# Attention in 128 steps: the outputs of four tiles back stand between the two parts of a tile's scores, and the transposes of two tiles back close the step

### What does this kernel compute?

```python
q = jnp.einsum('nd,hdk->hnk', node_matrix, Wqs)
k = jnp.einsum('nd,hdk->hnk', node_matrix, Wks)
v = jnp.einsum('nd,hdk->hnk', node_matrix, Wvs)
scores = jnp.einsum('hqk,hmk->hqm', q, k) * kd ** (-0.5)
scores = scores + IDENTITY_BIAS * eye - MASK_VAL * (1.0 - adj)
att = jax.nn.softmax(scores, axis=-1)
return jnp.einsum('hqm,hmk,hko->qo', att, v, Wo)
```

### What does the change do?

In a step, PE's order was scores of chunks 0 and 1, transposes of tile t - 2, scores of chunks 2 and 3, (in the first three steps, values), products of tile t - 4. It becomes scores 0 and 1, products of tile t - 4, scores 2 and 3, transposes of tile t - 2, (values). The other engines' programs, all operations and all waits stay as they are.

```diff
             for t in range(STEPS):
                 row_scores(t, range(0, 2))
+                if t >= LAG:
+                    row_products(t - LAG)
+                row_scores(t, range(2, NCH))
                 if t >= 2:
                     row_turned(t - 2)
-                row_scores(t, range(2, NCH))
                 for v in values_beside(t):
                     values(v)
-                if t >= LAG:
-                    row_products(t - LAG)
             for t in range(STEPS - 2, STEPS):
                 row_products(t - 2)
                 row_turned(t)
```

### What did one profiled run look like?

The page is one execution under the profiler, slowest core; times in us unless marked ns, Lnnn a source line. Parts: engine busy times, 40 slices in busy tenths (PEclk is TensorE's granted clock), DMA queues, the critical chain, the costliest instruction groups (busy, mean ns, idle before and its releaser), DMA issues.

```text
span 1099.1 us, 28681 instructions
## 1 busy us (share of the span) xinstructions
PE 1037.1 (94%) x11302; PEld 678.1 (62%) x11302; DVE 856.5 (78%) x2798; ACT 732.6 (67%) x834; POOL 363.6 (33%) x289
## 2 busy tenths in 40 slices
PE   6989999897989989999999999999999999879998
PEld 3546667563544436777777777777777777765443
DVE  6556666653675559999999999999999999687777
ACT  4566465445554468999999999999899999444000
POOL 1200000000000025666666666666666665300000
PEclk9999999998999999999999999999999999999999
DMA  4098989740002617788998789988889878600000
GB/s 177 20 247 188 212 183 204 128 111 1 1 1 108 242 34 138 144 153 158 140 170 154 144 168 141 161 150 155 163 145 158 152 149 155 151 1 1 25 27 27
DMA packets 372694, 136.93 MB, mean 125 GB/s; under 512 B 357560, under 2 KB 363344, under 8 KB 370256
## 3 DMA queue, kind: packets, MB, share of 16 engines
q1 hardware_dynamic: 372560, 135.09, 61.4%
HBM read 36.48 MB, written 10.49 MB: 43 GB/s over the span
## 4 chain that ended last, share of the span: by engine, by line
PE 53%; issue 8%; DVE 7%; ACT 2%; DMA 0%; POOL 0%; DVEq 0%; POOLq 0%
PE banks L683 13%; PE banks L456 12%; PE banks L668 9%; PE banks L655 8%; PE banks L654 8%; DVE arena L1313 2%; PE banks L724 1%; DVE RMX L1303 1%; PE banks L462 1%; ACT arena L914 1%; DVE X L1395 1%; DVE arena L1288 1%; PE banks L659 1%; PE banks L477 1%; DMA arena<-arena 0%
## 5 line engine op out<-in xcount | busy, mean ns | idle before, releaser
L1303 DVE CUSTOM_DVE_ANT_0 arena<-banks,MASK 128x512 f32<-128x512 f32 x512 | 333.9, 686 | 26.5 <-issue 22.4
L456 PE MATMUL banks<-arena 128*128 128x512 f16 (+3 forms) x1584 | 311.9, 349 | 10.0 <-DVE arena L1288 4.9
L430 POOL TENSOR_TENSOR arena<-arena 128x1024 f16<-128x1024 f32 (+1 forms) x128 | 289.5, 2262 | 72.9 <-ACT arena L922 72.9
L914 ACT ACTIVATE arena<-arena,RNEG 128x2048 f32<-128x2048 f32 x128 | 256.6, 2005 | 44.6 <-DVE RNEG L1309 44.6
L456 PEld LDWEIGHTS banks<-arena 128*128 128x128 f16 x1584 | 141.4, 98 | 167.9 <-DVE arena L1288 9.2
L683 PEld LDWEIGHTS banks<-arena 128*128 128x128 f16 x6144 | 196.0, 98 | 28.6 <-issue 2.3
L683 PE MATMUL banks<-arena 128*128 128x64 f16 x6144 | 200.9, 193 | 2.8 <-DMA arena<-arena 2.0
L654 PE MATMUL banks<-arena 128*128 128x512 f16 x512 | 194.2, 379 | 0.0
L655 PE MATMUL banks<-arena 128*128 128x512 f16 x512 | 194.0, 379 | 0.0
L1313 DVE TENSOR_TENSOR arena<-banks,arena 128x1024 f16<-128x1024 f32 (+1 forms) x128 | 146.9, 1148 | 7.1 <-ACT arena L931 7.1
L668 PEld LDWEIGHTS banks<-identf,arena 128*128 128x128 f32 x960 | 103.4, 141 | 58.2 <-issue 57.8
(11 more groups left out here) (147 smaller groups left out, 911.8 us busy)
## 6 DMA issues: line engine op xcount, KB each, us to landing
arena<-adj SPq DMA_DIRECT2D x16, 1024.0 KB, 6.9
qk_scratch<-arena SPq DMA_DIRECT2D x16, 512.0 KB, 3.6
arena<-qk_scratch SPq DMA_DIRECT2D x48, 128.0 KB, 3.1
arena<-arena SPq DMA_TRANSPOSE x288, 3.4
arena<-qk_scratch SPq DMA_DIRECT2D x16, 256.0 KB, 4.0
arena<-w_ffn SPq DMA_DIRECT2D x1, 2056.0 KB, 7.7
X<-x SPq DMA_DIRECT2D x2, 1024.0 KB, 7.3
y<-X SPq DMA_DIRECT2D x16, 128.0 KB, 1.7
```

The costliest lines, as they stand in the source:

```text
L430: nc.gpsimd.tensor_tensor(PNl[t % 3][:, cols], PF[t % 3][:, cols], PNh[t % 3][:, cols], ALU.subtract).then_inc(row_low, 1)
L456: last = pe.matmul(ps, left(a, k), right(b, k), start=(n == 1), stop=(n == 3 * KD), skip_group_check=True)
L914: act.activation(PF[t % 3], PF[t % 3], ACT.Exp, bias=RNEG[:, t % 4:t % 4 + 1], accum_out=RSUMS[:, t % 8:t % 8 + 1]).then_inc(row_exp, 1)
L1303: dve.tensor_tensor_reduce(out=PF[t % 3][:, cols], in0=PS[n][:, :], in1=MASK[:, i, cols], scale=1.0, scalar=-3e38, op0=ALU.add, op1=ALU.ma ...
```

### What were the times without the change?

| | |
|---|---|
| median of 3 runs | 1098.99 us (1098.57 to 1100.27) |
| the profiled execution | 1100.87 us, its span 1099.1 us, granted clock 0.990 |
| PE busy | 1037.1 us, 94% of the span |
| DVE busy | 856.5 us, 78% |
| ACT busy | 732.6 us, 67% |
| GpSimd busy | 363.6 us, 33% |
| transfers, queue 1 | 61.4% of 16 engines' span |
| scores, L654 and L655, 128x512 | 379 ns each, x1024 |
| products, L683, 128x64 | 193 ns each, x6144 |
| PE's transposes, L668 | 277 ns each, x960 |
| masked maxima, L1303 | 686 ns each, x512 |
| exponential, L914 | 2005 ns each, x128 |
| high part, L922 | 896 ns each, x128 |
| turned high part, L931 | 953 ns each, x128 |
| turned low part, L1313 | 1148 ns each, x128 |
| low part on GpSimd, L430 | 2262 ns each, x128 |

### Faster or slower?

The edit cost 1.9% of the run time.

The changed kernel takes 1120.37 us, the median of 4 runs (1116.23 to 1123.84), against 1098.94 us (1098.57 to 1100.27) for the kernel before in the same comparison: ratio 1.0188, 95% interval 1.0167 to 1.0210, so 1.9% or 21.4 us slower. The profiled execution is the shortest of the four: 1116.23 us, its span 1114.4 us, granted clock 0.994 (before: 0.990). The clock is not what changed.

What follows compares the result with a forecast made beforehand. It took PE's wait on DVE for the transposes' banks to close the nearly full step: 26 us at most gained, about 0.15 of 0.2 us a step given back, leaving 6 us: 1093 us, range 1075 to 1112.

Steps and rivals of the forecast that it cites:

- What bounds the step before: Attention step of 4.23 us: PE waits about 0.2 us for DVE to free the transposes' banks, 26 us at most.
- What the change moves together: In PE's step, exponentials come about 1.1 us later and products about 1.7 us earlier, using 2.8 us of slack.
- The slack itself: Between a low part's landing, 3.4 to 4.3 us after issue, and its products: 2.7 to 3.6 us.
- What the wait costs: PE waits for low-part transfers in part of the steps, giving back about 0.15 of 0.2 us; 6 us stay gained.
- The transfers' time: Low part issued at 703.25 us lands 3.4 to 4.3 us later, at 706.7 to 707.6.
- The way to the other side: Low parts land late in most steps; loop closes at about 4.3 us a step, near 1108 us; slower: chance 0.40.

### Why was the prediction wrong?

The main cause first. The changed kernel is 21.4 us (1.9%) slower because PE stops before the products of a tile until the low 16-bit part of that tile has come through its transposing transfer: 39.4 us over the span, 2.0 us before. That eats the 26.0 us which moving the transposes alone gives, and more. With the new order of PE kept and only the low parts issued one tile sooner by SyncE, that wait is 2.6 us and the kernel takes 1072.75 us, 47.6 us less than the changed one. The same edit in the kernel before moves nothing (ratio 1.0002, 0.9993 to 1.0011).

The prediction was 1093 us, a range of 1075 to 1112 us, with 0.47 for faster and 0.40 for slower. The time lies above the range, on the other side. Step by step:

- **What bounds the step before: right.** It said that PE waits about 0.2 us a step until DVE has read the two banks of the transposes, 26 us in 128 steps at most. With the transposes moved behind all scores and the products left last, the kernel takes 1073.5 us, 26 us less, and PE is busy for 67.99 of the 68 us from 676 to 744. Of 58.2 us of idle time before the transposes' weight loads over the span 23.2 us stay then, so taking about half of it for their usual spacing was near enough. Of 4.23 us a step about 4.0 remain. The 26 us are there in full.
- **What the change moves together: right in kind, too small.** It said that the exponentials come 1.1 us later in PE's step and the products 1.7 us earlier, 2.8 of 2.7 to 3.6 us of slack. Counted from the step's first scores, the products begin 2.85 us later before (703.21 to 706.06) and 0.86 us with the new order and the low parts issued sooner, where PE waits for neither (703.16 to 704.02), 2.0 us earlier; the exponential comes at 4.17 us before (703.21 to 707.38) and at 5.35 us then (703.16 to 708.51), 1.2 us later. That makes 3.2 us. Besides, the low part goes out behind the high part of the next tile, and its products are due three steps after that: with steps 0.2 us shorter they are due another 0.6 us sooner. 3.8 us is more than the slack, so PE waits if the step is to get shorter at all. The slack itself was counted with median landings of 3.4 and 4.3 us; before the change 32 of 105 low parts took over 4.0 us, up to 6.0.
- **What the wait costs: this step failed.** It said that 0.15 of the 0.2 us a step would be given back, so that 6 us stay. It took the wait for a shortfall that eats up to the whole of the gain. But the wait delays the scores' second half and the transposes behind it, with them DVE and ACT, with them the next parts, and so the next transfer: it closes a loop, and while it is closed the time of a step is the length of the loop over its steps, whatever PE could do. The chain of waits in the changed kernel's trace gives this length: products at 703.37, transposes finished at 706.68, ACT's turned high part until 707.73, DVE's low part and the start of its next maxima at 708.91, four maxima until 711.49, the exponential and the high part from 711.69 to 714.77, the issue of the high part and behind it of the low part of the tile before at 716.39, its landing at 720.79, products at 720.92. 17.55 us for four steps are 4.39 us in this stretch. A shorter loop leaves DVE out, since ACT itself is late with the turned high part and so with the exponential behind it: 13.31 us over three steps, 4.44 each. All of these durations stood in the profile before, the landing with 3.4 us in the median and 4.3 us from 700 to 712 us. With 3.4 us for the 4.4 us above the loop of four steps is an estimated 16.6 us, 4.14 a step; with 4.3 us it is 17.5 us, 4.37 a step. Against the 4.23 us of before, the sum would have told that at best 0.1 us a step stays and that the sign hangs on the landing. The prediction did not make this sum: it put 0.15 us without one, and 4.3 us a step only for its case on the other side.
- **The transfers' time: the late landings count, not the median.** Low parts landed 3.4 us after their issue before and 4.0 us in the changed kernel in the median, but 3.8 and 3.9 us in the mean, and the kernel with the transposes behind all scores and the products left last has a mean of 4.0 us and takes 1073.5 us. What the chain of the changed kernel passes are the late ones, 4.0 to 5.2 us from 600 to 900 us. In the loop of four steps each microsecond is a quarter of a microsecond a step.
- **The way to the other side: the right one, too small.** It was told as low parts that land late in most steps, with a loop of about 4.3 us and 1108 us. The mechanism is what happened, though PE waited for the transfer before 51 of about 115 products after 470 us, in under half of the steps and not in most. Over the whole attention, its first and last steps included, the mean step was 4.46 us, against 4.30 before (566.8 and 546.5 us over 127).

That the place of the transposes would hold up ACT and DVE is not the cause by itself: their waits rose (DVE's on ACT to 42.0 us from 7.1), but with the transposes in the same place and the low parts sooner they are 6.4 us. The place of the products is: moved back behind the second half of the scores, 0.86 us later, with the transposes still last, PE's wait before them falls from 39.7 to 19.1 us and the time to 1098.1 us.

Issuing low parts sooner works through SyncE's program order: a tile's low part stood behind the next tile's high part, and in the changed kernel the one issued at 716.39 had been ready since 712.89. The Trainium skill, in "DMA: Bandwidth & Descriptors", section "Anatomy of one DMA — SWDGE (gpsimd) path", says that DMA engines do not wait on semaphores and that any such wait happens on the issuing sequencer before dispatch. The traces agree, for transfers that SyncE issues: issued in its own tile's turn, the low part leaves at 702.05 us, 0.02 us after GpSimd has made it. With that the loop, of about the same length, comes back to the products one tile later: 17.4 us by the same durations (to the high part 11.4, GpSimd 2.4, landing 3.4 and the starts between), now over five steps. That is an estimate of 3.5 us a step, and of 3.7 with a late landing of 4.5 us, below the 4.0 that PE needs.

The page "Perfetto Trace Analysis" of the Trainium skill, section "Optimization Strategies", advises, where the matmul engine idles for other engines, to optimize those that block the critical path. The traces agree on where to look, though no engine had to become faster here: in the kernel before the block was DVE's reading of the banks (50.2 us of idle time before the transposes from 470 to 1020 us, part of it the usual spacing of weight loads), in the changed one the low transfer (36.0 us before the products).

### What carries over to other kernels?

Before work is moved forward in a pipelined step, add up the whole loop that comes back to it, through every engine and transfer and in the programs' order of issue, and divide by the number of steps it spans: if that is more than the busiest engine's step, the loop sets the time, and if it is more than the old step (here 4.39 us against 4.23), the change loses. Take the late landings of the transfers for the sum, not their median. Moving a consumer forward and moving its producers back both spend the same slack. Try the halves of such a reordering one by one, and look at what the transfer's issue stands behind: here either the products left in place or a transfer issued one tile sooner gives 2.4% where both moves together cost 1.9%.

### What did the runs show of the hardware?

In these runs the kernels in which PE waits for transfers scatter more: four runs of the changed kernel spread over 7.6 us (1116.23 to 1123.84), those with neither wait over 0.9 us (1073.10 to 1073.95) and 3.2 us (1071.21 to 1074.38), the kernel before over 1.7 us. That the waits are the reason is not shown.

The transposing transfers do not land alike, with the same bytes and the same two issues a step: in every kernel many low parts land some 3.3 us after their issue and many others only after more than 4 us. Over 4.0 us took 32 of 105 before, 51 of 101 in the changed kernel, 28 of 105 with the low parts issued sooner and 47 of 106 with the products left last (issues from 500 to 940 us). What makes a transfer land late was not tried.
